# Layer boundary of a five-layer GIN: feature halves normalised one after the other, four units projected by halves

## The edit

- **Late second halves.** Of chunks 4, 5 and 6 `hidden` makes only half 0 in its old place. The three second halves come behind all first halves (`late_halves`). For that the sums of a chunk stay in half 1's columns of `h1` until they are used, in place of the one buffer `aggT`; half 1 of chunk 6 gets columns 128 to 228 of bank 4.
- **Each half alone.** DVE takes the statistics of half 0 of chunks 4 to 6, makes half 0's scale and shift, and then does the same for half 1. Each half has its own `bn_aggr`, square root and four chained small operations, and two more ahead of them: the mean with `b1` added and a copy without it.
- **No copy of the last five halves.** Half 1 of chunk 4 and both halves of chunks 5 and 6 stay in their banks until ACT applies scale, shift and relu from there (`relu_bank`). ACT makes 12 relus a layer, DVE two, of 512 columns (half 1 of unit 1) and 472 (half 0 from column 2048 to 2520).
- **Projection.** Units 0 to 3 have a bank each (0 to 3). Their first halves are projected first, then their second halves; units 4 to 6 follow whole, each behind the bias addition that frees its bank. PE waits for each unit and half alone. The aggregation uses banks 3 and 0 in place of 0 and 1.
- The 15 filler products are gone.

```diff
-WARM_START, WARM_TAIL, WARM_FLAG, WARM_NORM = 45, 4, 4, 15
+WARM_START, WARM_TAIL, WARM_FLAG = 45, 4, 4
+LATE = 4
+HALVES = [(c, h) for c in range(LATE) for h in range(2)] + [(c, h) for h in range(2) for c in range(LATE, CHUNKS)]
+EVICTED = 2 * LATE + 1
+FIRST_UNITS = 4
...
-            agg_ps, w2_ps = banks[0:2], banks[2:4]
+            agg_ps, edge_ps, bound_ps = (banks[3], banks[0]), banks[1], banks[2]
+            w2_ps = banks[0:FIRST_UNITS]
             w1_ps = [banks[4:6], banks[6:8]]
+            def w1_bank(c, h):
+                if (c, h) == (CHUNKS - 1, 1):
+                    return w1_ps[0][0][:, P:P + WIDTHS[c]]
+                return w1_ps[c % 2][h][:, 0:WIDTHS[c]]
...
-                return aggT[:, 0:WIDTHS[c]] if c < CHUNKS - 1 else row[:, 0, 0:WIDTHS[c]]
+                return h1[:, 1, columns(c)]
...
+                    def hidden(l, c, halves=(0, 1)):
                         if c == 0:
                             pe.wait_ge(m_done, l + 1)
                             pe.wait_ge(w1_scaled, l + 1)
-                        if c >= 2:
-                            pe.wait_ge(h1_ev, l * CHUNKS + c - 1)
-                        for h in range(2):
-                            nc.tensor.matmul(w1_ps[b][h][:, 0:w], m6[:, h * P:(h + 1) * P], s6[:, c * LW:c * LW + w],
+                        for h in halves:
...
+                    def late_halves(l):
+                        for c in range(LATE, CHUNKS):
+                            hidden(l, c, (1,))
...
+                    def project(l, u, h):
+                        relus_wait(l, u, h)
                         r = rows_of(u)
                         for j in range(tiles_of(u)):
-                            for h in range(2):
-                                a = u * UW + j * P
-                                last = nc.tensor.matmul(w2_ps[u % 2][0:r, j * P:(j + 1) * P], h1[:, h, a:a + r],
-                                                        wp[:, W2T + h * P:W2T + (h + 1) * P], start=(h == 0), stop=(h == 1))
-                        last.then_inc(w2_done, 1)
+                            a = u * UW + j * P
+                            last = nc.tensor.matmul(w2_ps[u % FIRST_UNITS][0:r, j * P:(j + 1) * P], h1[:, h, a:a + r],
+                                                    wp[:, W2T + h * P:W2T + (h + 1) * P], start=(h == 0 and j == 0),
+                                                    stop=(h == 1), skip_group_check=True)
+                        return last
...
+                        for u in range(FIRST_UNITS):
+                            project(l, u, 0)
+                        for u in range(FIRST_UNITS):
+                            project(l, u, 1).then_inc(w2_done, 1)
...
-                            hidden(l, c - 1, (c - 1) % 2)
-                        hidden(l, CHUNKS - 1, 0)
-                        keep_busy(WARM_NORM)
-                        for u in range(UNITS):
-                            project(l, u, final)
+                            hidden(l, c - 1, (0, 1) if c - 1 < LATE else (0,))
+                        hidden(l, CHUNKS - 1, (0,))
+                        late_halves(l)
+                        projections(l, final)
...
+                    def relu_bank(c, h):
+                        nc.scalar.activation(h1[:, h, columns(c)], w1_bank(c, h), ACT.Relu, bias=shift[:, h, 1:2],
+                                             scale=scale[:, h:h + 1]).then_inc(relu_done, 1)
...
+                        deviation(l, 0)
+                        act.wait_ge(bn_ready, 2 * l + 1)
+                        for u in range(3):
+                            relu(0, u * UW, (u + 1) * UW)
+                        deviation(l, 1)
+                        relu(0, 3 * UW, 4 * UW)
+                        act.wait_ge(bn_ready, 2 * l + 2)
+                        relu(1, 0, UW)
+                        relu(1, 2 * UW, 3 * UW)
+                        relu(1, 3 * UW, LATE * LW)
+                        relu_bank(4, 1)
+                        if not final:
+                            high_piece(l, 0)
+                        relu_bank(5, 0)
+                        if not final:
+                            high_piece(l, 1)
+                        relu_bank(5, 1)
+                        relu_bank(6, 0)
+                        relu_bank(6, 1)
+                        if not final:
+                            for u in range(2, UNITS):
+                                high_piece(l, u)
...
+                    def bn(l, h, steps):
+                        one = slice(h, h + 1)
+                        dve.wait_ge(st_done, l * len(HALVES) + half_at(CHUNKS - 1, h) + 1)
+                        V.bn_aggr(mv[:, h, :], stats[:, h, :]).then_inc(mv_done, 1)
+                        dve.wait_ge(mv_done, 2 * l + h + 1)
+                        V.tensor_tensor(means[:, h, 0:1], mv[:, h, 0:1], wp[:, B1 + h:B1 + h + 1], ALU.add)
+                        V.tensor_copy(means[:, h, 1:2], mv[:, h, 0:1])
+                        dve.wait_ge(sd_done, 2 * l + h + 1)
+                        steps.then(V.reciprocal(rstd[:, one], sd[:, one]))
+                        steps.then(V.tensor_tensor(scale[:, one], rstd[:, one], wp[:, BNW + h:BNW + h + 1], ALU.mult))
+                        steps.then(V.tensor_tensor(ms[:, h, :], means[:, h, :], scale[:, one].to_broadcast([P, 2]), ALU.mult))
+                        V.tensor_tensor(shift[:, h, :], wp[:, BNB + h:BNB + h + 1].to_broadcast([P, 2]), ms[:, h, :],
+                                        ALU.subtract).then_inc(bn_ready, 1)
...
+                    def normalise(l):
                         steps = Steps(dve, bn_c, l * BN_STEPS)
                         dve.wait_ge(l_c, 16)
-                        dve.wait_ge(st_last, l + 1)
                         for h in range(2):
-                            last = V.bn_aggr(mv[:, h, :], stats[:, h, :])
-                        last.then_inc(mv_done, 1)
-                        dve.wait_ge(sd_done, l + 1)
-                        V.tensor_tensor(mean_b, mv[:, :, 0], wp[:, B1:B1 + 2], ALU.add)
-                        steps.then(V.reciprocal(rstd, sd))
-                        steps.then(V.tensor_tensor(scale, rstd, wp[:, BNW:BNW + 2], ALU.mult))
-                        steps.then(V.tensor_tensor(ms, mean_b, scale, ALU.mult))
-                        V.tensor_tensor(shift, wp[:, BNB:BNB + 2], ms, ALU.subtract).then_inc(bn_ready, 1)
-                        v = h1[:, 1, 0:UW]
-                        dve.wait_ge(h1_ev, (l + 1) * CHUNKS)
-                        dve.wait_ge(bn_ready, l + 1)
-                        steps.then(V.tensor_scalar(v, v, scale[:, 1:2], shift[:, 1:2], ALU.mult, ALU.add))
-                        V.tensor_scalar(v, v, 0.0, None, ALU.max).then_inc(relu0_done, 1)
+                            for c in range(LATE, CHUNKS):
+                                statistics(l, c, h)
+                            bn(l, h, steps)
+                        dve.wait_ge(bn_ready, 2 * l + 2)
+                        dve.wait_ge(h1_ev, (l + 1) * EVICTED)
+                        relu(l, 1, UW, 2 * UW, steps)
+                        relu(l, 0, 4 * UW, (LATE + 1) * LW, steps)
```

More of the change, by code:

```diff
@@ L1189, in gin_program @@
         with ExitStack() as ctx:
-            aggT = sb(ctx, "aggT", [P, LW], F32)
+            tail = sb(ctx, "last_unit", [P, 2 * D], F32)
             uw = sb(ctx, "bound_parts", [P, HID], F32)
@@ L1230, in gin_program @@
             o_st = sem("out_stored")
-            BN_STEPS = 4
+            BN_STEPS = 8
+            RELU_WAITS = (
+                ((1, 0), (5, 0)),
+                ((2, 0), (0, 1)),
+                ((3, 0), (6, 0)),
+                ((4, 0), (8, 0)),
+                ((9, 2), (10, 0)),
+                ((11, 0), (12, 0)),
+                ((11, 0), (12, 0)),
+            )
             WSTEPS, M_STEPS = 16, 4
@@ L1243, in unit_view @@
                 if u == UNITS - 1:
-                    return aggT[0:r, half * D:(half + 1) * D].rearrange("p (k f) -> p k f", k=k)
+                    return tail[0:r, half * D:(half + 1) * D].rearrange("p (k f) -> p k f", k=k)
                 return h1[0:r, half, u * UW:u * UW + k * P].rearrange("p (k f) -> p k f", k=k)
@@ L1291, in _ @@
                         else:
-                            sp.dma_start(out[u * UW:N_NODES, :], aggT[0:LAST_ROWS, D:2 * D]).then_inc(o_st, 16)
+                            sp.dma_start(out[u * UW:N_NODES, :], tail[0:LAST_ROWS, D:2 * D]).then_inc(o_st, 16)
                     sp.wait_ge(o_st, 16 * UNITS)
@@ L1401, in _ @@
                     for c in range(CHUNKS):
[L1402 removed]
+                        hidden(0, c, (0, 1) if c < LATE else (0,))
                         if c == 1:
                             bounds(0)
[L1405 to L1407 removed]
+                    late_halves(0)
+                    projections(0, False)
                     for l in range(1, LAYERS - 1):
@@ L1435, in relu, with evac_h1 @@
-                    def relu(l, u):
```

(47 more changed lines are left out.)

99 lines of the change are left out of this document (50 added, 49 removed).

## The program it belongs to

```
h = relu(layernorm(x))                      # x: 3125 nodes x 128
for l in range(5):
    agg_x = segment_sum(h[src], dst) + h    # 103125 edges with the self loops
    agg_e = segment_sum(edge_attr @ ew.T + eb, dst) + eb
    g = concat([agg_x, agg_e], 1) @ w1.T + b1            # 3125 x 256
    g = (g - mean(g, 0)) * rsqrt(var(g, 0) + eps) * bn_w + bn_b
    h = relu(g) @ w2.T + b2                 # 3125 x 128
    if l < 4: h = relu(h)
out = x + h
```

## Where the time went without the edit

| | |
|---|---|
| median of 3 runs | 654.09 us (653.67 to 656.76) |
| profiled execution, first to last instruction | 654.4 us |
| mean granted clock of TensorE | 0.985 |
| PE, share of the span | 94% |
| DVE | 50% |
| ACT | 40% |
| POOL | 8% |

### Profiler output for the unedited kernel

How to read it: one execution, slowest core, us unless ns; L and a number is a source line. 1 busy time by engine, 2 the same in 40 slices (tenths; PEclk the granted TensorE clock), 3 DMA queues, 4 the chain that set the end, 5 groups by cost and what they waited for, 6 DMA issues and landing times.

```text
span 654.4 us, 13238 instructions
## 1 busy us (share of the span) xinstructions
PE 614.9 (94%) x5644; PEld 378.7 (58%) x5644; DVE 328.7 (50%) x663; ACT 261.2 (40%) x569; POOL 53.6 (8%) x59
## 2 busy tenths in 40 slices
PE   6788899879999989999999999999999999999996
PEld 5677687746566644744446644457544457444456
DVE  6998989979899827512114421125411216101034
ACT  0388877646676716502116311117111118012133
POOL 5550214400000000000000000000000000000000
PEclk9898889999999999999999999999999999999999
DMA  4990000000000000100000100000100000100033
GB/s 145 322 283 4 3 4 27 7 7 2 4 5 3 3 4 2 32 1 1 1 2 1 32 1 1 2 1 2 32 1 1 1 3 1 32 1 1 1 97 102
DMA packets 13322, 19.25 MB, mean 29 GB/s; under 512 B 2263, under 2 KB 7397, under 8 KB 13251
## 3 DMA queue, kind: packets, MB, share of 16 engines
q1 hardware_dynamic: 12099, 16.00, 8.1%
q0 software_dynamic: 1152, 2.20, 1.3%
HBM read 16.26 MB, written 1.60 MB: 27 GB/s over the span
## 4 chain that ended last, share of the span: by engine, by line
PE 59%; DVE 2%; ACT 1%; issue 0%; POOLq 0%; DVEq 0%
PE bank L1311 40%; PE bank L1375 9%; PE bank L1347 8%; PE bank L1341 2%; ACT h L1431 1%; DVE bn_stats L1535 1%; DVE h L1556 0%; DVE h L1557 0%; PE bank L1358 0%; PE bank L241 0%; DVE h L1576 0%; ACT bn_small L1444 0%; PE bank L1300 0%; DVE bn_small L1551 0%; DVE bn_small L1550 0%
## 5 line engine op out<-in xcount | busy, mean ns | idle before, releaser
L1311 PE MATMUL bank<-adj,h_pieces 128*128 128x504 bf16 (+1 forms) x1372 | 263.5, 351 | 0.0
L1311 PEld LDWEIGHTS bank<-adj,h_pieces 128*128 128x128 f16 x1372 | 123.0, 97 | 141.4 <-issue 10.2
L1535 DVE BATCH_NORM_STATS2 bn_stats<-bank 128x6 f32<-128x504 f32 (+1 forms) x70 | 42.8, 627 | 219.2 <-PE bank L1347 218.6
L944 ACT ACTIVATE adj<-bank 128x450 bf16<-128x450 f32 x175 | 95.3, 548 | 64.1 <-PE bank L804 60.4
L1422 ACT ACTIVATE aggT<-bank 128x504 f32<-128x504 f32 x24 | 14.2, 591 | 261.0 <-PE bank L1347 223.7
L431 DVE TENSOR_TENSOR h<-iota_lo,h 128x1536 bf16<-128x1536 bf16 (+2 forms) x95 | 86.0, 905 | 9.9 <-PE bank L804 7.4
L796 PE MATMUL bank<-h 128*128 128x75 bf16 x1064 | 69.2, 201 | 17.5 <-DVE h L431 14.9
L827 PE MATMUL bank<-h,adj 128*17 128x40 f32 (+11 forms) x1752 | 77.5, 204 | 7.7 <-DVE h L606 5.6
L437 PE MATMUL bank<-adj,h_pieces 128*128 128x450 bf16 x343 | 83.5, 355 | 0.9 <-POOL adj L568 0.9
L796 PEld LDWEIGHTS bank<-h 128*128 128x128 bf16 x1064 | 55.7, 99 | 45.8 <-DVE h L431 24.0
L827 PEld LDWEIGHTS bank<-h,adj 128*17 128x17 f32 x1752 | 67.3, 102 | 12.5 <-DVE h L606 9.4
(11 more groups left out here) (156 smaller groups left out, 382.4 us busy)
## 6 DMA issues: line engine op xcount, KB each, us to landing
adj<-attr SPq DMA_DIRECT2D x1, 2524.5 KB, 22.7
adj<-attr SPq DMA_DIRECT2D x1, 1963.5 KB, 14.8
weights<-wpack SPq DMA_DIRECT2D x5, 323.0 KB, 3.1
out<-h SPq DMA_DIRECT2D x6, 256.0 KB
adj<-attr SPq DMA_DIRECT2D x1, 1402.5 KB, 6.3
adj<-attr SPq DMA_DIRECT2D x2, 561.0 KB, 4.7
h<-mpack SPq DMA_DIRECT2D x5, 179.0 KB, 2.3
adj<-order SPq DMA_DIRECT2D x2, 202.0 KB, 2.6
```

The costliest lines, as they stand in the source:

```text
L944: nc.scalar.activation(out_view(u), bank_view(n % CNT_BANKS), ACT.Copy).then_inc(s_ev, 1)
L1311: last = nc.tensor.matmul(agg_ps[b][:, 0:w], hp[:, k, s, :], adj[:, k, c * LW:c * LW + w], start=(k == 0 and s == 0), stop=stop and s == p ...
L1535: V.bn_stats(stats[:, h, ds(c * 6, 6)], w1_ps[b][h][:, 0:cols]).then_inc(st_last if last and h == 1 else st_done, 1)
```

## On the chip

New time over old: 0.9769, so faster.

| | median | ratio to before |
|---|---|---|
| before | 655.42 us (653.67 to 658.83, 4 runs) | |
| changed | 639.93 us (638.48 to 641.04, 4 runs) | 0.9769, 95% interval 0.9744 to 0.9793 |
| changed, timed again | 640.51 us (639.55 to 641.64, 5 runs) | 0.9779, 95% interval 0.9756 to 0.9803 (before beside it: 655.21 us, 17 runs) |

What follows compares the result with a forecast made beforehand. The prediction took PE's work and its waits at five layer boundaries as the bound, only the waits being shortenable by order. Gains of 11.85 and 1.90 us took 654.4 to 640.65, stated as 640.3 us; range 636.8 to 646.5.

Steps and rivals of the forecast that it cites:

- Half 0's chain: From chunk 5's first product through statistics, square root and small operations: first relu at 3.71 us, projection at 4.64.
- The hand-over from ACT to PE: Between ACT's first relu and PE's projection: 0.13 us, added to the relu's 0.80.
- PE's remaining wait: Ahead of the first projection, after PE's late halves end at 3.77 us: 0.87 us idle, bounds 2.66 and 3.80.
- First layer: First-layer boundary, where chunk 6's half 0 waits for a copy: projection at 258.61 for 260.51, 1.90 us gained.
- Cover of half 1's chain: Inside the projection, four first halves run from 4.64 to 8.32 us; half 1's first relu starts at 6.96.
- A relu from a bank: ACT's relu of a half left in its bank, inside the projection: priced at 0.68 us.
- the thinnest cover: Late in the projection, half 1 of chunk 5 is there at 12.66 us and wanted at 12.93: 0.27 us spare.
- Late halves as cover of half 0's chain: Before the projection, PE makes chunks 4 to 6's second halves until 3.77 us while half 0's chain runs.
- The sum: All five boundaries together: 11.85 us from the later four plus 1.90 from the first layer, 13.75 us gained.
- The base: Whole kernel: the gain was taken from the profiled span of 654.4 us, put 0.3 us above the median.
- The clock: Bare wait ahead of projections: rival 3 said a lowered clock loses 1.72 us per stretch, 648.9 or 657.5 us; chance 0.05.

Runs made afterwards that it cites:

- whole units, filled: The changed kernel with every unit projected whole (half 0, then half 1) and nine filler products between unit 0's halves: 652.50 us.
- halves in place, filled: The changed kernel with half 1 of chunks 4 to 6 made right behind half 0, and eight filler products ahead of the projection: 649.84 us.
- whole units: The changed kernel with every unit projected whole (half 0, then half 1), without filler: 657.32 us, ratio 1.0032.
- halves in place: The changed kernel with half 1 of chunks 4, 5 and 6 made right behind half 0, without filler: 653.03 us, ratio 0.9954.

## Looking back

### Why the prediction was right, point by point

- **Half 0's chain.** Forecast from the first product: 2.23 to `bn_aggr`, 2.59, 2.93, 3.71 and 4.64 to the projection. Measured at the last boundary: 2.16, 2.54, 2.86, 3.64 and 4.51; at the third 2.16, 2.54, 2.87, 3.65 and 4.60. The price of a single `bn_aggr`, of which the rows had only a pair, was right: one starts the square root 0.38 us later (616.82 to 617.20), where 0.36 was forecast. The hand-over from ACT to PE, for which I had taken DVE's 0.13, is 0.07 at the last boundary (618.30 + 0.80 to 619.17) and 0.15 at the third (436.35 + 0.80 to 437.30); why the two differ isn't shown.
- **PE's remaining wait.** Forecast 0.87; the profile has 0.63, 0.54 at the last boundary and 0.36 in the first layer, which counts from the modelled end of the last product. From the first product the projection came 0.13 us earlier than forecast at the last boundary and 0.04 at the three before it.
- **First layer.** Forecast 1.90 us; from the first product the projection comes 15.85 us later for 17.71, 1.86 less.
- **Cover of half 1's chain.** Its first relu was forecast at 6.96 and PE's wish at 8.32; no wait inside any projection shows in PE's waits. At the third boundary that relu is done at 440.39, and PE comes to its columns at 440.98 (437.30 + 4 x 0.92). A relu from a bank was mis-sized, 0.75 us for 0.68, and the thinnest cover held all the same: half 1 of chunk 5 is done at 445.23, and PE comes to it at 445.58. That the cover is needed was shown by whole units, filled: 11.4 us.
- **Late halves as cover of half 0's chain.** Shown by halves in place, filled: 7.9 us, as worked out ahead. Of this the cover is 1.07 us at each later boundary, and 0.79 are earlier statistics. The two parts together, 19.3 us, are more than the gain of 13.9: each was taken out with the other in place, so they aren't to be added, and no run leaves out both. Nor does a run take out the halves' own chains or the relus from the banks; what these two are worth by themselves is not shown.
- **The sum.** Forecast 13.75 us; the layers lost 13.9 us in the first pair of profiles and 14.3 in the second. By boundary the forecast was 2.93, 3.06, 2.93 and 2.93 and 1.90 in the first layer; measured are 2.95, 3.09, 2.96 and 3.04 and 1.86. The medians fell by 15.5 and 14.7 us; the first interval, 13.6 to 16.8 us, takes in the profiles' 13.9.
- **The base was off.** I took the profiled span as the run's time. The profiled runs after took 638.48 us for a span of 636.7 and 654.14 for 652.1, so a run is some 2 us over its span. The profile of before had a long stretch ahead of the layers, which hid this: 654.4 stood beside 654.09. The two errors cancelled. That the total came within 0.4 us is luck; only the difference was sound.
- **The clock.** The rival was a bare wait that lowers it. It didn't come true here, but it is real. Waits of 3.64 to 3.77 us without work lowered the clock behind all five boundaries, waits of 2.00 to 2.07 us (whole units) behind three of five, of 1.85 to 1.94 us behind two of five, of 0.63 us and less behind none. The Trainium skill says ("TensorE: Matmul & The Clock Gate", Part 1: The HAM clock gate) that "the default state is throttled, and activity releases the throttle". The runs without filler agree in kind: where the clock fell, it was 0.50 to 0.67 over the first 4 us of work behind the wait and came back with the work. The changed kernel can do without a filler because the wait became short. The new order made the filler superfluous; it didn't show it to be useless: without it the kernel before loses 9.2 us of its layers (620.8 for 611.6).
- **My own expectations of two runs** were 5 us too low, above all since I had priced their waits and left out the clock that a longer bare wait costs. With filler whole units take 4.8 us less and halves in place 3.2; the other 1.8 us of the latter don't show in its layers, which are 7.9 us over the changed kernel's for an expected 8.

### What to carry to other kernels

A reduction over all data, with a scalar chain behind it, can be cut along the features: finish one part's inputs first, and make the other part's inputs while the first part's chain runs; then start the consumer on the first part while the second's chain runs. Both covers were needed here. By what a cover is shorter than its chain, the consumer waits: 0.63 us stayed ahead of the projection. When a wait grows or loses its filler in an experiment, look at the granted clock behind it before the difference is put down to the order.

### What was not expected

- The stretch ahead of the layers, with the same code in all twelve profiles, took between 239.05 and 243.19 us. Spans of single profiles differ by that much without any change, so a change to a late stage is read from that stage.
- A bare wait of 1.85 to 1.94 us between dense stretches was enough to lower the granted clock, to 0.60 and 0.67 over the next 4 us, but in two of five cases. What decides between them stays open.
